# Masked keys as null keys, two normalisations moved to GpSimd, output weight centred: a fused decoder layer on one core

## The chip, the cores and the metric

One core of a Trainium2 chip. The metric is the device time of one execution in microseconds. The program is hand-scheduled: each engine has its own instruction stream, and the order between engines is made of semaphores alone. TensorE does the matmuls, VectorE (DVE in the profile) and ScalarE (ACT) read PSUM and SBUF, GpSimd (POOL) reads SBUF only and issues the indirect DMAs, SyncE (SP) issues the others.

## What is computed

One post-norm decoder layer over 64 sequences of 128 tokens of width 128. `mask` is all ones in the data, but the kernel must honour it.

```python
x = LN(x + self_attention(x))                 # one head, causal
# cross-attention: 16 heads of 64, context [64, 120, 96], a null key and value in front
q = (LN(x) * g_norm) @ Wq ; k, v = split(context @ Wkv)
k = concat([null_k, k]) ; v = concat([null_v, v])
sim = where(full_mask, q k^T / 8, -max)
out = softmax(sim) @ v @ Wout
x = LN(x + LN(out) * g_out)
# mixture of experts: 8 experts, top 2, capacity 2560 rows, gelu(inp) * gate
x = LN(x + moe(x))
```

## The kernel before

The 64 sequences are worked in 16 groups of 4 (GB = 4, NG = 16); step k = 0..3 of a group is the cross-attention of one sequence, and each step has two halves of 8 heads (HH = 8). The software pipeline is three deep: in a step, TensorE makes the scores of the present sequence (`score`), turns and weighs the probabilities of the one before (`turn_probs`, `weigh`, flag p), and multiplies the output weight for it or the one before that (`combine`, flag q). Group 0 and 1 and the last are written out, the others are a loop (`all_groups`).

One half-step goes round the engines. TensorE writes scores of 8 heads by 121 keys into two PSUM banks (`ps_s`), VectorE takes the maximum (`top`, L946) and subtracts it (`shifted`, L949), ScalarE takes the exponential (`P`, L700), VectorE sums and inverts (`sum_probs`, L956, L958), GpSimd multiplies by the reciprocal (`norm_probs`, L528), and a step later TensorE turns the result through PSUM (L1207), ScalarE copies it (`PT`, L652), TensorE multiplies by V (L1309) and ScalarE copies the result (`OT`). The scores of a half wait for the `shifted` of the half before it, as there is one `ps_s`. The V matmuls of a step wait for the OT copy.

The mask enters on TensorE: in every half-step a pair of bfloat16 matmuls, one for each bank, first writes 0 or a large negative number into all 968 columns (`mask_scores`, L1290: the selector `sel` of GpSimd picks the sequence's row of `mask_b`), and the 16 score matmuls add to it. The null key is column 120 of `kT`, written once.

In step 3 the next group is prepared. GpSimd runs norm_probs, `self_rstd` (variance to reciprocal root), `split_ctx` (the context in a high and a low float32r part, L459 and L462), then rs_o for the output normalisation, norm_probs again, two scatters, `select` and `self_scale`. VectorE normalises x1 (`self_apply`, L916). TensorE turns x1, starts the projections of k from the split context (`project`, parts 0 and 1, L1211 to L1213), and then does the rest of them, 16 parts in all. The self-attention of the next group is spread over steps 0 to 2.

The output of the cross-attention stands in `ps_w` bank W. VectorE takes its mean and variance (`out_stats`, L1014, L1016), forms (value - mean) * g_out (`centred`, L1018), GpSimd forms rs_o (L498, L499), and `out_residual` (L1029) adds x1; after the fourth sequence VectorE normalises x2 (`out_apply`, L1047). The routing (`route_top2`, `route_ranks`, `route_slots`) runs on VectorE with 128x8 to 128x64 operands; GpSimd scatters token rows into expert slots (`scatter`, L534). After the last group TensorE is kept busy by idle matmuls (`spin`, L1481), then come the experts (40 tiles of 512 rows) and the last normalisation.

At the start SyncE loads the weights, the first group's inputs and, as the tenth to thirteenth transfer, the mask and the null key. GpSimd writes constants and splits the first context in between.

Lines that the change touches: L307 to L325 (loads), L356 (context load), L459 to L481 (GpSimd set-up), L498, L576 and after (GpSimd's group), L870 to L940 (VectorE set-up), L956 to L1009, L1012 to L1050, L1211, L1290.

## Time and profile before

| what | value |
| --- | --- |
| time, median of 3 runs | 1259.18 us (1256.08 to 1260.95) |
| profiled execution, its own time | 1259.79 us |
| span of the profiled execution | 1257.8 us |
| mean granted TensorE clock | 0.969 |
| PE busy | 1160.7 us (92%) |
| DVE busy | 951.2 us (76%) |
| POOL busy | 734.5 us (58%) |
| ACT busy | 714.5 us (57%) |
| PE's longest waits in the group loop, in total | 4.7 us for PT of ACT |

How to read it: set-up runs to about 31 us, the sixteen groups to about 955, routing and the wait for the last scattered rows to 985, the experts to about 1200, the last normalisation to the end. One group takes 58.1 us (the self-attention's first matmul of two groups starts at 500.66 and 558.80). "Busy" is a union of instruction times; matmuls overlap, so the distance from one start to the next tells what a matmul costs.

### The profile page before, as it was taken

Reading aid. Unit: us, or ns where it says so; the run is one execution under the profiler, and the core shown is the slowest. Engines: PE = TensorE matmul, PEld = TensorE weight load, DVE = VectorE, ACT = ScalarE, POOL = GpSimd, SP = SyncE. Lnnn points to the kernel's source line nnn. Section 1 sums busy time; section 2 is a strip of 40 time slices with the busy share of each in tenths; the row PEclk is TensorE's granted clock in tenths of the full one; section 3 lists DMA queues with packets and bytes.
Section 4 is the critical chain, followed back from the end, with each engine's and each line's share of the span. In section 5 each row is a group of like instructions: output and inputs, shape, how many; then the busy total and the mean of one; then the engine's idle time right before and its main releaser. Section 6 shows DMA issues by size and latency. Waiting matters only on the chain.

```text
span 1257.8 us, 28612 instructions
## 1 busy us (share of the span) xinstructions
PE 1160.7 (92%) x9880; PEld 980.6 (78%) x9880; DVE 951.2 (76%) x2200; ACT 714.5 (57%) x1134; POOL 734.5 (58%) x818
## 2 busy tenths in 40 slices
PE   6999999999999999999999999999998899999910
PEld 4888888888888888888888888888875588887810
DVE  3768787878778787878787877878786277776747
ACT  4666666666666666666666666666653133333316
POOL 5344475647464565647474646556566277777756
PEclk8999999999999999999999999999998899999965
DMA  7560210101010000101010101000001223332348
GB/s 250 215 182 26 74 42 13 42 15 35 17 31 25 23 29 18 38 10 44 17 35 13 35 17 31 25 23 21 5 22 37 64 88 102 91 90 79 95 139 278
DMA packets 62187, 76.62 MB, mean 61 GB/s; under 512 B 8538, under 2 KB 44387, under 8 KB 62144
## 3 DMA queue, kind: packets, MB, share of 16 engines
q1 hardware_dynamic: 52928, 59.06, 15.3%
q0 software_dynamic: 9216, 17.01, 4.1%
q8 instruction: 25, 0.41, 0.1%
q14 instruction: 18, 0.15, 0.0%
HBM read 35.73 MB, written 42.39 MB: 62 GB/s over the span
## 4 chain that ended last, share of the span: by engine, by line
PE 69%; DVE 13%; issue 8%; POOL 5%; DMA 3%; ACT 2%; DVEq 0%; POOLq 0%; ACTq 0%; SPq 0%
PE ps_work L1323 9%; PE ps_turned L1207 8%; PE ps_values L1309 8%; PE ps_scores L1295 6%; PE ps_values L1211 4%; PE ps_work L1211 3%; POOL result_rows L624 3%; PE ps_values L1213 3%; PE ps_values L1212 3%; PE ps_scores L1552 3%; PE ps_work L1213 3%; PE ps_work L1212 3%; PE ps_turned L1211 2%; PE ps_scores L1290 2%; PE ps_turned L1212 2%
## 5 line engine op out<-in xcount | busy, mean ns | idle before, releaser
L528 POOL TENSOR_TENSOR P<-P,rec 128x968 f32<-128x968 f32 x128 | 230.9, 1804 | 172.8 <-DVE rec L958 171.8
L946 DVE TENSOR_REDUCE top<-ps_scores 128x8 f32<-128x968 f32 x128 | 147.7, 1154 | 77.0 <-PE ps_scores L1295 73.7
L624 POOL DMA_INDIRECT result_rows<-kT,qT x160 | 157.3, 983 | 74.8 <-issue 47.6
L700 ACT ACTIVATE P<-shifted,rn 128x968 f32<-128x968 f32 x128 | 140.8, 1100 | 84.8 <-DVE shifted L949 84.5
L534 POOL DMA_INDIRECT routed_rows<-routed,slot x120 | 124.5, 1038 | 88.7 <-DVE slot L1005 55.3
L956 DVE TENSOR_REDUCE total<-P 128x8 f32<-128x968 f32 x128 | 147.9, 1156 | 28.9 <-ACT P L700 25.4
L949 DVE TENSOR_TENSOR shifted<-ps_scores,top 128x968 f32<-128x968 f32 x128 | 149.3, 1166 | 5.5
L1309 PE MATMUL ps_values<-PT,V 121*64 121x128 f32 x2048 | 143.4, 280 | 5.0 <-ACT PT L652 4.7
L1207 PE MATMUL ps_turned<-ident,P 128*121 128x128 f32 x1024 | 143.8, 283 | 1.9 <-POOL P L528 1.8
L652 ACT ACTIVATE PT<-ps_turned 121x1024 f32<-121x1024 f32 x128 | 130.3, 1018 | 19.8 <-PE ps_turned L1207 16.3
L1207 PEld LDWEIGHTS ps_turned<-ident,P 128*121 128x121 f32 x1024 | 121.6, 183 | 22.5 <-issue 18.3
L1295 PEld LDWEIGHTS ps_scores<-kT,qT 64*128 64x128 f32 x2048 | 135.5, 188 | 2.1
L1295 PE MATMUL ps_scores<-kT,qT 64*128 64x121 f32 x2048 | 134.2, 270 | 0.0
L1309 PEld LDWEIGHTS ps_values<-PT,V 121*64 121x64 f32 x2048 | 108.9, 136 | 28.8 <-issue 10.2
L1323 PEld LDWEIGHTS ps_work<-wout_sb,OT 128*128 128x128 f32 x1024 | 125.5, 193 | 6.6 <-ACT OT L652 0.9
L1323 PE MATMUL ps_work<-wout_sb,OT 128*128 128x128 f32 x1024 | 126.3, 277 | 0.7 <-ACT OT L652 0.7
L652 ACT ACTIVATE V<-ps_values 120x1024 f32<-120x1024 f32 x64 | 65.6, 1024 | 76.6 <-PE ps_values L1213 76.6
L652 ACT ACTIVATE OT<-ps_values 128x512 f32<-128x512 f32 x128 | 75.0, 586 | 46.4 <-PE ps_values L1309 46.4
L831 ACT ACTIVATE qT<-ps_values 128x1024 f32<-128x1024 f32 x40 | 41.1, 1027 | 99.3 <-PE ps_values L1213 99.3
L498 POOL TENSOR_SCALAR lne_o<-mv_o 128x1 f32<-128x1 f32 x64 | 14.9, 233 | 134.0 <-DVE mv_o L1016 134.0
L1552 PE MATMUL ps_scores<-w_e,kT 128*128 128x128 f32 x640 | 77.9, 275 | 0.5 <-DVE kT L1148 0.5
L1148 DVE TENSOR_TENSOR kT<-qT,ps_work 128x1024 f32<-128x1024 f32 x40 | 48.8, 1220 | 35.1 <-PE ps_work L1213 35.1
(235 smaller groups left out, 2425.4 us busy)
## 6 DMA issues: line engine op xcount, KB each, us to landing
routed_rows<-unused SPq DMA_DIRECT2D x20, 524.0 KB, 6.6
qT<-routed_rows SPq DMA_DIRECT2D x40, 262.0 KB, 2.7
qT<-result_rows SPq DMA_DIRECT2D x16, 512.0 KB, 4.6
xT<-in_xT_dram SPq DMA_DIRECT2D x16, 256.0 KB, 2.6
x_raw<-in_x_dram SPq DMA_DIRECT2D x16, 256.0 KB, 2.7
result_rows<-zeros SPq DMA_DIRECT2D x8, 512.0 KB, 6.7
result_rows<-x SPq DMA_DIRECT2D x16, 256.0 KB, 2.3
out_dram<-P SPq DMA_DIRECT2D x16, 256.0 KB, 3.7
```

The lines of the kernel that those rows point to most:

```text
L528: pool.tensor_tensor(part, part, rec[half][:].unsqueeze(2).broadcast_to([T, HH, KEYS]), ALU.mult).then_inc(s["probs_normed"], 1)
L534: pool.indirect_dma_start(out=xs_d, out_offset=bass.IndirectOffsetOnAxis(ap=(slot if rows is routed else slot_last)[:, j, b:b + 1], axis=0 ...
L624: pool.indirect_dma_start(out=ys_d, out_offset=bass.IndirectOffsetOnAxis(ap=xg[u % RING][:, r, D:D + 1].bitcast(I32), axis=0), in_=yg[u % ...
L652: return nc.scalar.activation(dst, src, ACT.Copy, **kw)
L700: nc.scalar.activation(P[k % 2][:, HH * half:HH * (half + 1), :].rearrange("p h j -> p (h j)"), shifted[half][:].rearrange("p b h j -> p ( ...
L946: chain.link(v.tensor_reduce(top[:], scores, AX_X, ALU.max))
L949: v.tensor_tensor(shifted[half][:], scores, top[:].unsqueeze(3).broadcast_to([T, 2, HB, KEYS]), ALU.subtract).then_inc(s["shifted_done"], 1)
L956: chain.link(v.tensor_reduce(total[half][:], part, AX_X, ALU.add))
L1207: return nc.tensor.transpose(dst, src, ident[:rows, :rows])
L1295: last = mm(ps_s[:, b, KEYS * i:KEYS * (i + 1)], qT[E * b:E * (b + 1), HB * half + i, k, :], kT[E * b:E * (b + 1), HB * half + i, k, :], s ...
L1309: last = mm(ps_v[E * (i % 2):E * (i % 2 + 1), half, T * (i // 2):T * (i // 2 + 1)], V[par][:, HH * half + i, :], PT[:, HB * (i % 2) + i // ...
L1323: last = mm(ps_w[:, W, 0:D], OT[:, j, :], wout_sb[:, j, :], start=(j == 0), stop=(j == 7))
```

## The change

Four things are changed together.

1. A masked key becomes a copy of the null key. The context gets a 97th row and a 121st column per sequence: the row is 1 for a hidden key and in the null column, and the key weight gets the null key as its 97th row. GpSimd multiplies the context by the mask (`ctx_masked`), so that a hidden key is projected to the null key. The scores are then made with no mask under them. The sum of the probabilities is corrected: it adds (minus the number of hidden keys) times the null column. Two small tables, valid and hidden, go from VectorE to device memory and are read back for every group.
2. GpSimd applies the normalisations of x1 (`self_apply`) and x2 (`out_apply`), four tensor_scalars of 128x128 each, in place of VectorE.
3. The output weight is centred once (`centre_wout`), so that the product has mean zero. `out_stats` becomes `out_scale` (one multiplication by g_out on VectorE), and the sum of squares comes from ScalarE (`square_out`).
4. The routing keeps running slots rather than counts (`taken` starts at the expert's first slot), which saves three small VectorE operations per group.

The spins before the experts are 62 for 58, and six are added behind the first turned rows.

```diff
-            def mask_scores(k):
-                for b in range(2):
-                    mm(ps_s[:, b, 0:HB * KEYS]..., sel[E * b:E * (b + 1), k, :],
-                       mask_b[...], start=True, stop=False)
...
-                              kT[...], start=False, stop=(i == HB - 1))
+                              kT[...], start=True, stop=True)
...
             def split_ctx(g):
-                pool.wait_ge(s["ctx_in"], g * 16 + 16)
+                pool.wait_ge(s["ctx_in"], g * 48 + 48)
+                alone(pool)
+                pool.tensor_tensor(ctxT[:C, :, 0:S2], ctxT[:C, :, 0:S2], valid[:], ALU.mult).then_inc(s["ctx_masked"], 1)
+                pool.wait_ge(s["ctx_masked"], g + 1)
                 alone(pool)
                 pool.tensor_copy(ctxT_hi[:], ctxT[:]).then_inc(s["ctx_hi_set"], 1)
...
+            def self_apply(g):
+                pool.wait_ge(s["x1_rstd"], g + 1)
+                wait(pool, s["x1_saved"], g)
+                wait(pool, s["x1T_done"], g)
+                wait(pool, s["r2_done"], GB * (g - 1) + 1)
+                alone(pool)
+                for b in range(GB):
+                    last = pool.tensor_scalar(x1[:, b, :], r1[:, b, :], mv1[:, b, 0:1], rs1[:, b:b + 1],
+                                              ALU.subtract, ALU.mult)
+                last.then_inc(s["x1_done"], 1)
...
                     if k == 3 and more(g):
                         self_rstd(g + 1)
+                        self_apply(g + 1)
                         pool.wait_ge(s["v_done"], GB * g + GB)
                         split_ctx(g + 1)
...
                     if k == 1 and routes(g):
                         pool.wait_ge(s["r2_var"], g)
                         rsqrt(rs2[:], mv2[:, :, 1], lne2[:]).then_inc(s["x2_rstd"], 1)
+                        out_apply(g)
...
-                        pool.wait_ge(s["scores_done"], 2 * GB * (g + 1))
-                        select(g + 1)
...
+            def square_out(n):
+                act.wait_ge(s["out_scaled"], n)
+                wait(act, s["out_rstd"], n - 1)
+                nc.scalar.activation(squares[:], ps_w[:, W, 0:D], ACT.Square, accum_out=sq_o[:]).then_inc(s["out_var"], 1)
...
+                    if q:
+                        square_out(GB * g + (k - 1))
                     if p:
                         keep_OT(cnt, 0)
...
             def sum_probs(m, par, half, b):
                 chain.link(v.tensor_reduce(total[half][:], part, AX_X, ALU.add))
+                chain.link(v.scalar_tensor_tensor(total[half][:], part[:, :, S2], group_hidden[:, b:b + 1], total[half][:],
+                                                  ALU.mult, ALU.add))
...
-                chain.link(v.bn_stats(st_o[:], ps_w[:, W, 0:D]))
-                v.bn_aggr(mv_o[:], st_o[:]).then_inc(s["out_var"], 1)
-                v.scalar_tensor_tensor(centred[:], ps_w[:, W, 0:D], mv_o[:, 0:1], g_out_bc[:], ALU.subtract,
-                                       ALU.mult).then_inc(s["out_centred"], 1)
+                v.tensor_tensor(scaled[:], ps_w[:, W, 0:D], g_out_bc[:], ALU.mult).then_inc(s["out_scaled"], 1)
...
+            sp.wait_ge(s["mask_set"], 1)
+            sp.dma_start(valid_d, mask_f[:]).then_inc(s["masks_out"], 16)
+            sp.dma_start(hidden_d, hide_f[:]).then_inc(s["masks_out"], 16)
...
+            sp.wait_ge(s["masks_out"], 16 * 2)
+            load_masks(0)
...
+            def centre_wout():
+                dve.wait_ge(s["wout_in"], 16)
+                chain.link(v.tensor_reduce(wmean[:], wout_sb[:], AX_X, ALU.add))
+                chain.link(v.tensor_scalar(wmean[:], wmean[:], -1.0 / D, None, ALU.mult))
+                v.tensor_tensor(wout_sb[:], wout_sb[:], wmean[:].unsqueeze(2).broadcast_to([128, H * E // 128, D]),
+                                ALU.add).then_inc(s["wout_set"], 1)
...
-            spin(58)
+            spin(62)
...
             turn_rows(0, 0)
+            spin(6)
```

## Rows read from the trace of the kernel before

**Rows 1.** windows: stretch in us, its length, busy us (instructions) by engine, clock, DMA

```profile
500.00:558.00 58.00, 57.63 (x534) 49.11 (x532) 47.44 (x107) 37.88 (x61) 34.01 (x37) 1.00 0.09 26
...
987.00:994.00 7.00, 6.37 (x17) 4.74 (x17) 1.24 (x2) 1.52 (x2) 0.00 (x0) 0.55 0.06 22
```

**Rows 2.** groups of instructions by line: xcount | busy, mean ns | idle before

```profile
L1290 PE MATMUL ps_scores<-mask_b,sel 64*128 64x484 bf16 x256 | 48.7, 376 | 2.1 <-DVE shifted L949 1.0 <-ACT qT L652 0.9
...
L528 POOL TENSOR_TENSOR P<-P,rec 128x968 f32<-128x968 f32 x128 | 230.9, 1804 | 172.8 <-DVE rec L958 171.8
...
L462 POOL TENSOR_TENSOR ctxT_lo<-ctxT,ctxT_hi 96x480 fp32r<-96x480 f32 x16 | 19.3, 1206 | 2.9 <-POOL ctxT_hi L459 2.9
...
L576 POOL COPY x_late<-x 128x384 f32<-128x384 f32 x16 | 8.4, 523 | 0.0
...
L498 POOL TENSOR_SCALAR lne<-mv 128x4 f32<-128x4 f32 x15 | 3.5, 233 | 0.0
```

**Rows 3.** timeline, TensorE, one period: start us, length us, line, [idle before]

```profile
504.70 0.38 PE L1290 MATMUL ps_scores<-mask_b,sel 64*128 64x484 bf16 x2
...
504.92 1.05 PE L1295 MATMUL ps_scores<-kT,qT 64*128 64x121 f32 x16
...
509.17 1.06 PE L1226 MATMUL ps_work<-xT,sA 128*128 128x128 f32 x8
...
517.86 0.50 PE L1211 MATMUL ps_values<-wv_hi,ctxT_hi 96*120 96x512 f32 x1
...
538.00 0.48 PE L1211 MATMUL ps_turned<-ctxT_hi,wk_hi 96*128 96x480 f32 x1
```

**Rows 4.** timeline, VectorE, the same period

```profile
505.14 0.16 DVE L1005 SCALAR_TENSOR_TENSOR slot<-over,slot_f 128x8 int32<-128x8 f32 x1
...
509.37 0.30 DVE L1014 BATCH_NORM_STATS2 st_o<-ps_work 128x6 f32<-128x128 f32 x1 [0.16 <-PE ps_work L1323]
...
510.03 0.35 DVE L1018 SCALAR_TENSOR_TENSOR centred<-ps_work,mv_o,g_out_bc 128x128 f32<-128x128 f32 x1
...
510.30 0.68 DVE L882 TENSOR_TENSOR sS<-ps_work,causal 128x512 f32<-128x512 f32 x1
...
525.52 1.17 DVE L946 TENSOR_REDUCE top<-ps_scores 128x8 f32<-128x968 f32 x1 [0.36 <-PE ps_scores L1295]
...
530.26 0.20 DVE L958 RECIPROCAL rec<-total 128x8 f32<-128x8 f32 x1
...
538.75 1.25 DVE L1029 SCALAR_TENSOR_TENSOR r<-centred,rs_o,x_late 128x128 f32<-128x128 f32 x1
```

**Rows 5.** timeline, ScalarE, the same period

```profile
511.79 0.39 ACT L663 ACTIVATE sP<-sS,s_nmax 128x128 f32<-128x128 f32 x1
...
512.08 0.19 ACT L663 ACTIVATION_READ_ACCUMULATOR sP<-sS,s_nmax 128x1 f32 x1
...
517.23 0.58 ACT L652 ACTIVATE OT<-ps_values 128x512 f32<-128x512 f32 x1
```

**Rows 6.** timeline, GpSimd, the same period

```profile
530.65 1.79 POOL L528 TENSOR_TENSOR P<-P,rec 128x968 f32<-128x968 f32 x1 [1.35 <-DVE rec L958]
...
534.50 1.21 POOL L462 TENSOR_TENSOR ctxT_lo<-ctxT,ctxT_hi 96x480 fp32r<-96x480 f32 x1 [0.18 <-POOL ctxT_hi L459]
```

**Rows 7.** timeline, TensorE, set-up

```profile
10.87 0.47 PE L1211 MATMUL ps_turned<-ctxT_hi,wk_hi 96*128 96x480 f32 x1
...
14.47 0.63 PE L1207 MATMUL ps_work<-ident,sP 128*128 128x128 f32 x4 [1.39 <-ACT sP L663]
```

**Rows 8.** DMA issues: xcount, KB each, median us to landing

```profile
ctxT<-in_ctxT_dram SPq DMA_DIRECT2D x16, 180.0 KB, 2.3
...
mask_u<-in_mask_dram SPq DMA_DIRECT2D x2, 7.5 KB, 4.7
```

**Rows 9.** timeline, TensorE, start of the experts

```profile
985.00 0.66 PE L1207 MATMUL ps_turned<-ident,qT 128*128 128x128 f32 x4 [1.07 <-DMA qT<-routed_rows]
...
987.16 0.77 PE L1211 MATMUL ps_values<-xgT_hi,w_hi 128*128 128x512 f32 x1 [1.50 <-DVE xgT_lo L1122]
```

More of the change, by code:

```diff
@@ L472, in _ @@
                                fill=MASKED, base=0, channel_multiplier=1).then_inc(s["causal_set"], 1)
-            chain.link(pool.memset(neg_half[:], -0.5))
-            chain.link(pool.memset(mask_b[:], 0.0))
-            chain.link(pool.memset(ident_b[:], 0.0))
-            for half in range(2):
-                chain.link(pool.affine_select(out=ident_b[:], in_=ident_b[:], pattern=[[-1, B]], compare_op=ALU.not_equal,
-                                              fill=1.0, base=-B * half, channel_multiplier=1))
             chain.link(pool.memset(zeros[:], 0.0))
-            chain.link(pool.memset(unused[:], 0.0))
-            pool.memset(taken[:], 0.0).then_inc(s["zero_set"], 1)
-            split_ctx(0)
-            select(0)
+            pool.memset(unused[:], 0.0).then_inc(s["zero_set"], 1)
             for t in (before, ones_b):
@@ L529, in norm_probs, with out_apply @@
                                    ALU.mult).then_inc(s["probs_normed"], 1)
+            def out_apply(g):
+                pool.wait_ge(s["x2_rstd"], g)
+                if not isinstance(g, int) or g >= 2:
+                    pool.wait_ge(s["rows_laid"], g - 1)
+                    pool.wait_ge(s["x2_saved"], g * 16 - 16)
+                    pool.wait_ge(s["x2T_done"], g - 1)
+                alone(pool)
+                for b in range(GB):
+                    last = pool.tensor_scalar(x2[:, b, :], r2[:, b, :], mv2[:, b, 0:1], rs2[:, b:b + 1],
+                                              ALU.subtract, ALU.mult)
+                last.then_inc(s["x2_done"], 1)
             def scatter(b, rows=routed):
@@ L866, in _ @@
             v = nc.vector
+            dve.wait_ge(s["mask_in"], 16)
+            chain.link(v.tensor_copy(mask_f[:], mask_u8[:]))
+            v.tensor_scalar(hide_f[:], mask_f[:], -1.0, 1.0, ALU.mult, ALU.add).then_inc(s["mask_set"], 1)
             dve.wait_ge(s["zero_set"], 1)
@@ L992, in route_slots @@
                 dve.wait_ge(s["rows_laid"], g)
-                chain.link(v.tensor_scalar(gate[:, 0, of], ex[:, of], 1.0, None, ALU.add))
+                chain.link(v.tensor_scalar(gate[:, of], ex[:, of], 1.0, None, ALU.add))
+                chain.link(v.tensor_tensor(over[:, of], pos[:, of], limit[:].unsqueeze(1).broadcast_to([T, n, X]), ALU.is_ge))
+                v.reciprocal(rows[:, 0, of, D + 1], gate[:, of])
+                chain.link(v.scalar_tensor_tensor(pos[:, of], over[:, of], float(SKIP), pos[:, of], ALU.mult, ALU.add))
@@ L999, in route_slots @@
-                v.tensor_scalar(first[:, :, of], r12[:, :, of], -float(CAP), float(X * CAP), ALU.mult, ALU.add)
-                chain.link(v.tensor_scalar(over[:, :, of], place[:, :, of], float(CAP), None, ALU.is_ge))
-                chain.link(v.tensor_tensor(slot_f[:, :, of], first[:, :, of], place[:, :, of], ALU.add))
-                v.tensor_scalar(rows[:, :, of, D + 1], gate[:, :, of], 1.0, None, ALU.mult)
-                v.tensor_scalar(rows[:, :, of, D].bitcast(I32), result_row[:, :, of], 1.0, None, ALU.mult)
@@ L1028, in out_residual @@
                 j = (k + 2) % GB
-                v.scalar_tensor_tensor(r2[:, j, :], centred[:], rs_o[:, 0:1], res, ALU.mult,
+                v.scalar_tensor_tensor(r2[:, j, :], scaled[:], rs_o[:, 0:1], res, ALU.mult,
                                        ALU.add).then_inc(s["r2_done"], 1)
@@ L1392, in group @@
                     if q:
[L1393 removed]
+                        wait(pe, s["out_var"], done - 2)
+                        if k == 2 and isinstance(g, int) and g == 0:
+                            pe.wait_ge(s["wout_set"], 1)
                         combine()
```

189 lines of the change are left out of this document (94 added, 95 removed).

## The prediction

> **What bounds the kernel now.** I read the stretches first: in a 58.00 us stretch of the group loop TensorE is busy 57.63 us, VectorE 47.44, ScalarE 37.88, GpSimd 34.01 [rows 1]. The reader should see that there is hardly an idle TensorE in it, so a matmul taken away is worth its issue distance, but only until another chain comes last. That "until" decides this case. I therefore read the timelines of one group, engine by engine, and took the distance between each thing TensorE waits for and the moment it wants it. Four steps k = 0..3 make a group, each with two halves of the heads; after step 3 come the projections of the next group, in which VectorE catches up. Fifteen such transitions carry the time.
>
> **The mask matmuls go.** A pair starts at 504.70 and the scores behind it at 504.92 [rows 3]: 0.22 us, eight times per group (1.76 us), 128 times in all, 28.2 us. The group in the rows shows the pair as 0.38 us long [rows 3] and the group of all 256 as 48.7 us busy [rows 2]; that is pipelined overlap, and the distance is what counts. The four extra columns per context of the projections (484 for 480) are under 1% of those matmuls: nothing.
>
> **What VectorE loses and gains.** Per step the statistics of the output go: 509.37 to the start of `centred` at 510.03, 0.66 us [rows 4]; `scaled` takes `centred`'s place at the same price. Per half one small scalar_tensor_tensor comes (the null column times the hidden count): 0.16 us on 128x8 [rows 4] and about 0.04 of chain, 0.20. The two normalisations leave. So VectorE has less to do, but in a relay what counts is the stretch of it that the next engine waits for, so I followed a group through.
>
> **The walk through a group.** All shifts are against the old group, counted from its first mask pair.
> - Step 1: by its self-attention scores three pairs are gone, -0.66. They end at 509.17 + 1.06 = 510.23 and the masking `sS` starts at 510.30, straight behind `centred` [rows 3, 4]. Without the statistics `sS` waits for the matmuls, so it moves by -0.66 too. The sum behind it, then the added 0.20: reciprocal, residual, max and shift of step 1 move by -0.46.
> - Step 2: the V matmuls start at 517.86, the copy of OT ended at 517.23 + 0.58 = 517.81 [rows 3, 5]. OT stands behind the exp of that shift. So TensorE, which could be 1.10 early (five pairs), is 0.46 early: the rest is absorbed here.
> - Step 2, second half: one more pair, -0.68. VectorE waited 0.36 us for these scores [rows 4], so it is synchronous here and moves by -0.68; behind it stands one added 0.20: the reciprocal that started at 530.26 [rows 4] moves by -0.48.
> - GpSimd then runs, without a pause worth the name, norm_probs, self_rstd, the context split: 530.65 to 534.50 + 1.21 = 535.71, 5.06 us [rows 6]. TensorE wants the split context at 538.00 [rows 3]: 2.29 us to spare.
> - Into exactly this chain the change puts x1's four tensor_scalars and the masking multiply. One tensor_scalar of 128x4 costs 0.233 and a copy of 128x384 0.523 [rows 2]; on the line between them 128x128 costs 0.33, four in a row about 1.25 with the hand-over. The multiply is the twin of L462, 1.21 us, and its wait that of the split, 0.18 [rows 2, 6]: 1.39. Together 2.65. The ends: 4 x 0.23 and 0.75 (a one-source multiply, at about the copy's price) give 1.7; 4 x 0.52 and L528's 1.80 + 0.18 [rows 2] give 4.1. I take 2.65, since both terms have a near twin.
> - So the split ends at 535.71 - 0.48 + 2.65 = 537.88, and TensorE, which would arrive at 538.00 - 0.68 - 0.44 = 536.88 (two more pairs), waits about 1 us and starts the projections at 537.93. **Gain per group: 0.07 us of 1.76.** Fifteen transitions: -1 us. At the ends it is -1.1 x 15 = -16 (TensorE's arrival is the limit) and +1.4 x 15 = +21.
> - The last group has no projections: -1.1 us.
>
> **Other edits in the loop.** x1 itself is ready sooner than before, as GpSimd takes no turn behind VectorE; x2's normalisation stands on GpSimd in step 1 ahead of a scatter and norm_probs, at the same price of 1.25 us; the timelines show more than that to spare before TensorE turns those probabilities, and if it were not there each group would lose the difference. The square on ScalarE costs about 0.39 + 0.19 us [rows 5], and waits for `scaled`; behind it are queued the OT copy and the next PT copy. In steps 0 to 2 it runs while the weighting matmuls still fill OT. In step 3 it pushes PT back by some 0.4 us, under the wait for the context: TensorE's wait for the context covers it. `select` goes from GpSimd, off the chain. All these I cost at nothing; without the 1 us wait the one in step 3 would cost 0.3 us per group.
>
> **A rule on moving such work.** The Trainium skill, "GPSIMD Engine Reference", section "Engine selection", says that a two-input elementwise operation is about half as fast on GpSimd as on VectorE, and one with one input near line rate. The multiply's twin agrees: 1.21 us for 480 elements. By the rule alone the move of x1's normalisation would be cheap, and by the walk it still costs all its time.
>
> **Set-up.** The context split used to let TensorE project at 10.87, and the turn of sP followed at 14.47 [rows 7]. Now it needs the mask loaded, two stores to memory and two loads back: two hops more, one behind the other. A landing takes 2.3 us for a context and 4.7 for the old small mask loads in the set-up's traffic [rows 8]; I take 3.3. Issues: stores leave at about 5.5 us, are there at 8.9, loads leave by 9.7, are there at 13; GpSimd then needs 1.4 + 1.8 = 3.2, so projecting starts at 16.2, and sP is turned behind three projections at 18.3: **+4 us** (+2 to +7 with hops of 2.3 and 4.7). Centring the output weight on VectorE in the first step, two passes over 1024 columns, each a little over the 1.17 us of the 968 columns in `top` [rows 4], 2.6 us in all, two thirds of it under idle time: +0.8.
>
> **Tail.** TensorE's clock was at 0.55 from 987 to 994 [rows 1], after gaps of 1.07 and 1.50 us [rows 9]. The longer spin and the new spin(6) fill these gaps. The stretch holds 6.37 us of TensorE work at the lower level (1.2 GHz) [rows 1], which takes about half at 2.4 GHz: -2.5 us if the clock stays, 0 if not. The routing has three small VectorE operations less, but GpSimd's row of scatters ends the phase: nothing.
>
> **Sum.** -1 (15 x 0.07) - 1.1 + 4 + 0.8 - 2.5 = +0.2 on the profiled execution's 1259.8 us, which is 0.6 above the median of the runs: about **1260 us**.
>
> **Rivals.**
> 1. *GpSimd is shorter than I say*, or the context is ready without being waited for: for it speaks that my stretch is a sum of twins and that 1 us is all there is to find. Then each group gains up to 1.1: 1260 - 15 = 1245. Full 28 us would need VectorE's relay in step 1 shorter as well; the OT row speaks against it.
> 2. *A collision on what VectorE and GpSimd share (slower).* In step 3 the residual took 1.25 us, though `centred` on as many elements took 0.35 [rows 4], and it ended with GpSimd's norm_probs of that moment; so it is in fifteen residuals, those of step 3. Elsewhere rs_o was ready before the reciprocal, and VectorE's residual came ahead of norm_probs. Now rs_o comes by way of ScalarE's square. In step 2 both start from the end of the exp: rs_o is there after the square (0.39 + 0.19 less overlap [rows 5]) and GpSimd's two small operations, about 0.9, so after 1.35 us; the reciprocal ends after the sum's 1.17, the added 0.20 and its own 0.20 [rows 4], 1.6 us: 0.25 apart. If the square comes over 0.25 us later than I say, GpSimd starts norm_probs first and the residual waits 1.80 us [rows 2]; VectorE was to be 0.5 us ahead of the next scores, so it is 1.3 us late, and with it GpSimd's chain: 15 x 1.3 = +20, 1280 us. The Trainium skill, same page, section "Key points", names contention with VectorE instructions that have two SBUF inputs; that is this residual, and it is the new small one on the sums too.
> 3. *GpSimd's operations dearer* (0.45 each, for instance as two pointer scalars read): +0.5 per group, 1268.
> 4. *The mask does not leave the path*: not possible, the instructions are gone.
>
> **How the numbers follow.** Forecast, 1253 to 1266: 0.48. Rival 1, 1243 to 1253: 0.24. Rival 2: 0.12. Rival 3 and a set-up at its dear end: 0.16. For 8 in 10: from 1246 to 1275, which leaves out half of rival 2 and a third of rival 1. A measurement of this kernel can tell about 0.5%, 6.3 us, from no change. So faster 0.24, same 0.48, slower 0.28.
>
> **What the profile after would show.** TensorE waits about 1 us before the first projection of each group (`ps_turned` from `ctxT_hi`), released by GpSimd's ctxT_lo; GpSimd goes from norm_probs to ctxT_lo in 7.7 us for 5.06; tensor_scalars of x1 take 0.33 each; the first projection starts near 16 us; granted clock 1.0 near the experts' start; the residual takes over 1 us in step 3 only. The forecast is wrong if TensorE does not wait there, if the residual is long in step 2, or if the four tensor_scalars together are far from 1.25 us.

## The result: 9% slower, and the profile after

The changed kernel takes **1371.89 us** (median of 4 runs, 1368.1 to 1380.33) against 1259.09 us; the ratio is 1.091, 95% interval 1.088 to 1.094. The forecast was 1260 (1246 to 1275): it missed by 112 us, on the slower side and far outside its range. The profiled execution took 1368.1 us, with a span of 1366.2; the mean granted clock fell from 0.969 to 0.940.

First, where the time sits. I took the start of the first scores block of each group (in before, of its mask pair for the first): the set-up up to the first of them grew from 31.5 to 40.5 us (+9.0), the fifteen periods between them from 868 to 969 us (+101), and from ScalarE's first copy for the experts to the end 272.1 us became 269.2 (-2.9). So the loop has nearly all of it. A period was 58.14 us; now it is 63.45 or 66.5, mostly in turns. The windows of after, one period of the shorter kind, a stretch of a longer one, and the start of the experts (columns as in [rows 1]):

```profile
556.40:619.90 63.50, 57.42 (x517) 48.51 (x516) 47.18 (x97) 39.18 (x69) 39.93 (x45) 1.00 0.09 27
...
541.00:547.80 6.80, 6.80 (x23) 5.06 (x22) 5.74 (x11) 2.58 (x5) 5.94 (x8) 0.50 0.27 74
...
1097.00:1104.00 7.00, 5.91 (x33) 4.30 (x32) 2.51 (x3) 2.22 (x3) 0.00 (x0) 1.00 0.23 82
```

In [rows 1] TensorE idled 0.37 us in 58; here it idles 6.1 us in 63.5. In the second row it never idles and runs at 0.50, the 1.2 GHz level. The third answers to the second of [rows 1]: there the clock is up now. What TensorE waits for, over the whole run (what waits, what releases it, us in all, times, longest):

```profile
PE ps_turned L1259 <- POOL ctxT_lo L482: 28.3, 14, 5.4
PE ps_turned L1255 <- POOL P L551: 18.2, 18, 1.9
PE ps_scores L1339 <- DVE shifted L991: 15.1, 15, 1.1
PE ps_work L1255 <- POOL x L532: 14.0, 10, 4.8
```

The longest of the first row (5.4) and of the fourth (4.8) are in the set-up; in the loop the context is waited for 13 times, 1.4 to 2.0 us each. Three of these four hang on GpSimd. Its timeline in that period shows why (start us, length us; the rows answer to [rows 6]):

```profile
580.59 3.13 POOL L563 TENSOR_SCALAR x<-r,mv,rs 128x128 f32<-128x128 f32 x4 [0.33 <-POOL rs L509]
583.91 1.12 POOL L570 DMA_INDIRECT routed_rows<-routed,slot  x1 [0.18 <-issue]
...
586.32 1.81 POOL L551 TENSOR_TENSOR P<-P,rec 128x968 f32<-128x968 f32 x1
...
588.50 0.57 POOL L509 TENSOR_TENSOR rs_o<-lne_o,neg_half 128x1 f32<-128x1 f32 x1
589.05 1.79 POOL L551 TENSOR_TENSOR P<-P,rec 128x968 f32<-128x968 f32 x1
...
597.16 1.80 POOL L551 TENSOR_TENSOR P<-P,rec 128x968 f32<-128x968 f32 x1 [3.28 <-DVE rec L1007]
...
599.32 1.05 POOL L509 TENSOR_TENSOR rs<-lnt,neg_half 128x4 f32<-128x4 f32 x1
600.76 3.13 POOL L532 TENSOR_SCALAR x<-r,mv,rs 128x128 f32<-128x128 f32 x4 [0.38 <-POOL rs L509]
603.86 1.11 POOL L476 TENSOR_TENSOR ctxT<-ctxT,valid 96x480 f32<-96x480 f32 x1
605.14 0.59 POOL L479 CAST ctxT_hi<-ctxT 97x484 fp32r<-97x484 f32 x1 [0.17 <-POOL ctxT L476]
605.91 1.20 POOL L482 TENSOR_TENSOR ctxT_lo<-ctxT,ctxT_hi 97x484 fp32r<-97x484 f32 x1 [0.18 <-POOL ctxT_hi L479]
```

Four tensor_scalars take **3.13 us**, 0.78 each, where the prediction had 1.25 and 0.33. From norm_probs to ctxT_lo the chain takes 9.95 us (597.16 to 607.11), where it was 5.06 and was to be 7.7. And x2's four stand ahead of two scatters and norm_probs: the reciprocal for the norm_probs of 586.32 had ended at 582.92, so that one is 3.4 us late. VectorE in the same period, whose last row answers to the residual in [rows 4]:

```profile
582.72 0.20 DVE L1007 RECIPROCAL rec<-total 128x8 f32<-128x8 f32 x1
...
587.55 0.62 DVE L1004 SCALAR_TENSOR_TENSOR total<-P,group_hidden,total 128x8 f32<-128x8 f32 x1
...
589.26 1.74 DVE L1078 SCALAR_TENSOR_TENSOR r<-scaled,rs_o,x 128x128 f32<-128x128 f32 x1 [0.85 <-POOL rs_o L509]
...
608.08 1.88 DVE L1078 SCALAR_TENSOR_TENSOR r<-scaled,rs_o,x_late 128x128 f32<-128x128 f32 x1 [2.06 <-POOL rs_o L509]
```

The residual of step 2 starts at 589.26, behind the norm_probs of 589.05, and ends 0.16 us after it: 1.74 us instead of 0.35. So it is in 14 of the 16 groups. That is rival 2, with 0.12 of the chances, and it came about by another cause than it named. TensorE shows the four places where the period stretches; the last row is the one of 538.00 in [rows 3]:

```profile
588.19 1.13 PE L1255 MATMUL ps_turned<-ident,P 128*121 128x128 f32 x8 [1.08 <-POOL P L551]
...
594.20 1.16 PE L1339 MATMUL ps_scores<-kT,qT 64*128 64x121 f32 x16 [1.11 <-DVE shifted L991]
...
604.03 0.63 PE L1255 MATMUL ps_work<-ident,x 128*128 128x128 f32 x4 [0.97 <-POOL x L532]
...
607.17 0.49 PE L1259 MATMUL ps_turned<-ctxT_hi,wk_hi 97*128 97x484 f32 x1 [1.92 <-POOL ctxT_lo L482]
```

### The profile page after: what moved, and what is told of

The parts are those of the page before. It is cut to its first block, busy times and chain, and to the rows that moved or that the text cites. A ratio compares the mean times of both kernels' runs of the same rounds, so it can differ in the third digit from the quotient of the medians.

```text
span 1366.2 us, 28385 instructions
## 1 busy us (share of the span) xinstructions
PE 1192.1 (87%) x9635; PEld 997.4 (73%) x9635; DVE 949.9 (70%) x2048; ACT 736.5 (54%) x1262; POOL 832.7 (61%) x941
## 4 chain that ended last, share of the span: by engine, by line
PE 43%; POOL 19%; issue 17%; DVE 16%; DMA 2%; ACT 1%; POOLq 1%; SPq 0%; DVEq 0%; ACTq 0%
POOL result_rows L660 5%; PE ps_work L1367 5%; PE ps_scores L1339 4%; PE ps_turned L1255 4%; PE ps_values L1353 4%; DVE total L1003 3%; PE ps_work L1259 3%; PE ps_turned L1259 3%; POOL x L532 3%; PE ps_work L1260 2%; PE ps_work L1261 2%; PE ps_turned L1261 2%; PE ps_turned L1260 2%; DVE top L988 2%; POOL routed_rows L570 2%
## 5 line engine op out<-in xcount | busy, mean ns | idle before, releaser
L1003 DVE TENSOR_REDUCE total<-P 128x8 f32<-128x968 f32 x128 | 148.2, 1158 | 61.2 <-ACT P L736 58.9
L1339 PE MATMUL ps_scores<-kT,qT 64*128 64x121 f32 x2048 | 148.0, 284 | 16.3 <-DVE shifted L991 15.1
L1255 PE MATMUL ps_turned<-ident,P 128*121 128x128 f32 x1024 | 143.8, 283 | 18.2 <-POOL P L551 18.2
L1353 PE MATMUL ps_values<-PT,V 121*64 121x128 f32 x2048 | 147.3, 285 | 5.6 <-ACT PT L688 5.3
L1339 PEld LDWEIGHTS ps_scores<-kT,qT 64*128 64x128 f32 x2048 | 124.3, 187 | 34.1 <-DVE shifted L991 19.2
L1367 PEld LDWEIGHTS ps_work<-wout_sb,OT 128*128 128x128 f32 x1024 | 130.7, 200 | 7.8 <-ACT OT L688 1.3
L1367 PE MATMUL ps_work<-wout_sb,OT 128*128 128x128 f32 x1024 | 130.7, 283 | 0.9 <-ACT OT L688 0.9
L688 ACT ACTIVATE V<-ps_values 120x1024 f32<-120x1024 f32 x64 | 65.6, 1024 | 81.4 <-PE ps_values L1261 81.4
L508 POOL TENSOR_SCALAR lne_o<-sq_o 128x1 f32<-128x1 f32 x64 | 12.1, 189 | 114.8 <-ACT squares L754 111.9
L1591 PEld LDWEIGHTS ps_scores<-w_e,kT 128*128 128x128 f32 x640 | 74.6, 192 | 1.2 <-DVE kT L1196 1.1
```

The costliest lines, as they stand in the source:

```text
L688: return nc.scalar.activation(dst, src, ACT.Copy, **kw)
L1003: chain.link(v.tensor_reduce(total[half][:], part, AX_X, ALU.add))
L1255: return nc.tensor.transpose(dst, src, ident[:rows, :rows])
L1339: last = mm(ps_s[:, b, KEYS * i:KEYS * (i + 1)], qT[E * b:E * (b + 1), HB * half + i, k, :], kT[E * b:E * (b + 1), HB * half + i, k, :], s ...
L1353: last = mm(ps_v[E * (i % 2):E * (i % 2 + 1), half, T * (i // 2):T * (i // 2 + 1)], V[par][:, HH * half + i, :], PT[:, HB * (i % 2) + i // ...
L1367: last = mm(ps_w[:, W, 0:D], OT[:, j, :], wout_sb[:, j, :], start=(j == 0), stop=(j == 7))
```

## The experiments

| kernel | us | ratio to before, 95% | period, us |
| --- | --- | --- | --- |
| before | 1259.09 | | 58.14 |
| changed | 1371.89 | 1.088 to 1.094 | 63.45 and 66.5 |
| e1, both normalisations on VectorE | 1258.01 | 0.9989 to 1.0011 | 57.90 |
| e2, x1's on VectorE | 1312.63 | 1.0400 to 1.0457 | 60.37 and 63.6 |
| e3, x2's on VectorE | 1355.72 | 1.0729 to 1.0813 | 61 to 65.3 |
| e4, constants for pointers | 1353.95 | 1.0722 to 1.0792 | 62 to 65.2 |
| e5, other forms | 1349.81, one run | | 60.3 to 65.0 |
| e6, fillers | 1347.66 | 1.0668 to 1.0738 | 63.45 mostly |
| e7, before without pairs | 1249.15 | 0.9895 to 0.9942 | 57.54 |
| e8, e1 and OT first | 1256.72 | 0.9973 to 0.9993 | 57.77 |
| e9, e8 and direct first masks | 1253.25 | 0.9954 to 0.9979 | 57.77 |
| e10, e1 without the correction | 1275.53 | 1.0129 to 1.0160 | 58.73 and 60.3 |
| e11, e10 and one residual later | 1284.64 | 1.0192 to 1.0223 | 58.9 and 60.5 |
| e12, e9 and two residuals later | 1269.33 | 1.0068 to 1.0102 | 58.58 |

e4, e5, e7, e10 and e11 leave out part of the computation, which is named with each.

**e1 to e3: which part costs.** The applies go back to VectorE, where they stood; the rest of the change stays.

```diff
-                        self_apply(g + 1)          # GpSimd, step 3
-                        out_apply(g)               # GpSimd, step 1
+                    if k == 3 and more(g):         # VectorE
+                        self_apply(g + 1)
+                    if k == 2 and routes(g):       # VectorE
+                        out_apply(g)
```

> The changed kernel with both normalisations (x1 and x2) back on VectorE, in their old places; all else as changed. Theory A (the price of GpSimd's tensor_scalars, 0.78 us each and 3.13 for four, is what made the kernel slower): a group falls from 63.5 us to 57 to 58, and the whole to 1245 to 1260 us. Theory B (the detour of the sum of squares over ScalarE brings rs_o late, and VectorE's residual then collides with norm_probs in step 2): the collision stays without the applies, some 1.3 us per group over the old 58.1, 1275 to 1285 us. Theory C (the masking multiply in front of the context split is the cause): TensorE still waits over 1 us for the split context in each group, 1265 us or more.

> Only x1's normalisation is back on VectorE; x2's stays on GpSimd in step 1. Theory A: x2's four operations push norm_probs of step 1 behind the turn that wants it (1.08 us of waiting in the changed kernel) and through it rs_o and the residual of step 2 (1.1 us): 2 to 3 us per group over the kernel with both on VectorE, 1275 to 1295 us. Theory B: no difference to the kernel with both on VectorE, within 5 us.

> Only x2's normalisation is back on VectorE; x1's stays on GpSimd in step 3 before the context split. Theory A: TensorE waits about 3 us per group there (for x1 and for the context), 1290 to 1310 us. Theory B: no wait for x1 or the context beyond 1 us, the residual of step 2 takes over 1 us, within 5 us of the changed kernel.

With both back the time is 1258.01 us, the same as before: **the two moved normalisations are the whole loss**, 114 us. Alone, x2's move costs 54.6 us (e2 minus e1) and x1's 97.7 (e3 minus e1): both are dearer than their theories A had it (1275 to 1295 and 1290 to 1310 us), and the two prices together, 152 us, are more than the loss. The periods at full clock do add up: 60.37 in e2 and 60.96 in e3 are 2.47 and 3.06 us above e1's 57.90, together 5.53, and the 63.45 of the changed kernel is 5.55 above. What doesn't add up is the clock. Over the fifteen periods it was 1.00 in e1, and less in e2 and in e3 (stretch, its length, busy us by engine, clock):

```profile
36.49:952.69 916.20, 869.39 (x7640) 736.93 (x7640) 711.28 (x1475) 585.90 (x1013) 537.86 (x588) 0.98 0.13 41
```

```profile
39.90:1002.40 962.50, 903.08 (x7640) 759.41 (x7640) 686.29 (x1471) 589.28 (x1013) 539.48 (x592) 0.93 0.12 38
```

In the changed kernel it was 0.96. The half-clock stretches of these loops are 37.5, 126.3 and 85.3 us long in all: x1's move alone brings more of them than both moves together. In e1 none of the 16 residuals of step 2 is long, so the square on ScalarE does not by itself bring the collision; in e2 15 of 16 are long (1.74 us), in e3 none. So it is x2's apply on GpSimd that brings it: it makes rs_o late. TensorE's waits, rows of e1, e2 and e3 in this order:

```profile
PE ps_values L1269 <- ACT OT L685: 7.8, 17, 0.5
```

```profile
PE ps_turned L1264 <- POOL P L550: 18.2, 18, 1.9
PE ps_scores L1348 <- DVE shifted L997: 16.4, 16, 1.3
```

```profile
PE ps_turned L1260 <- POOL ctxT_lo L482: 33.5, 16, 4.6
PE ps_work L1256 <- POOL x L532: 20.4, 16, 4.8
```

The four waits of after split cleanly: the probabilities and shifted belong to x2's apply, x1 and the context to x1's.

**e4 and e5: what such an operation costs.** e4 puts constants where the pointers to mean and rstd stood, which leaves out both normalisations; e5 leaves one arithmetic step in x1's, so that its scaling is left out, and writes x2's, complete, as two tensor_tensors over 128x512.

```diff
-  pool.tensor_scalar(x1[:, b, :], r1[:, b, :], mv1[:, b, 0:1], rs1[:, b:b + 1], ALU.subtract, ALU.mult)
+  pool.tensor_scalar(x1[:, b, :], r1[:, b, :], 0.0, 1.0, ALU.subtract, ALU.mult)                 # e4
+  pool.tensor_scalar(x1[:, b, :], r1[:, b, :], mv1[:, b, 0:1], None, ALU.subtract)               # e5
+  pool.tensor_tensor(x2[:], r2[:], mv2[:, :, 0:1].broadcast_to([T, GB, D]), ALU.subtract)        # e5
+  pool.tensor_tensor(x2[:], x2[:], rs2[:].unsqueeze(2).broadcast_to([T, GB, D]), ALU.mult)       # e5
```

> The changed kernel with both normalisations on GpSimd, but with constants (subtract 0, multiply by 1) in place of the per-partition mean and reciprocal root, so x1 and x2 stay unnormalised: this leaves out that part of the computation. If the per-partition scalars are what is dear, one operation takes about 0.33 us (as on the line between 128x4 and the 128x384 copy) and the kernel comes to 1250 to 1270 us. If it is the two arithmetic steps, it stays at 0.78 us and about 1370 us.

> The changed kernel with both normalisations on GpSimd in other forms. x1's is four tensor_scalars of one arithmetic step (subtract the mean, one pointer; the scaling by rstd is left out, so x1 is centred only); x2's is complete, as two tensor_tensors of 128x512 with the statistics broadcast. Measured so far: 783 ns with two steps and two pointers, 632 ns with two steps and constants, 1107 ns for the mask multiply of 96x480 tensor_tensor. Theory 'GpSimd pays for every arithmetic step of a tensor_scalar': x1's falls to about 0.35 to 0.45 each (four: 1.4 to 1.8 us instead of 3.13). Theory 'a tensor_scalar over 128 columns costs what it costs': it stays at 0.6 to 0.78. For x2 both expect 2 x 1.1 to 1.25 = 2.2 to 2.5 us, if a broadcast operand costs nothing; 3.6 us (2 x 1.8) if it is priced like the probabilities' product of 968 columns per element with broadcast. Time: 1340 to 1365 by the first theory, near 1365 by the second.

GpSimd's groups in e4 (xcount | busy us, mean ns), then x1's and x2's operations in e5's timeline:

```profile
L532 POOL TENSOR_SCALAR x<-r 128x128 f32<-128x128 f32 x64 | 39.7, 638 | 5.3 <-POOL rs L509 5.3
```

```profile
589.73 2.36 POOL L532 TENSOR_SCALAR x<-r,mv 128x128 f32<-128x128 f32 x4 [0.38 <-POOL rs L509]
...
635.33 1.04 POOL L561 TENSOR_TENSOR x<-r,mv 128x512 f32<-128x512 f32 x1 [0.38 <-POOL rs L509]
636.45 1.04 POOL L562 TENSOR_TENSOR x<-x,rs 128x512 f32<-128x512 f32 x1
```

Two steps with pointers cost 0.78 us, two with constants 0.63 to 0.64, one with a pointer 0.60. So the two pointers make 0.15 us of the price and the second step next to nothing: a tensor_scalar on 128x128 costs 0.6 us or more here in every form tried. In e4 neither price held that had been named (0.33 and 0.78), nor either time; in e5 the first theory falls by the price of the operation, though one run can't tell the two by the time. A tensor_tensor of four times as many elements costs 1.04, so the whole normalisation is 2.08 us as two of them, against 3.13. It would still be 2.08 us in step 3's chain, where by the walk of the prediction (2.29 - 0.64 - 1.39) about 0.26 us was left to spare.

**e6: the clock.** Eight matmuls that nothing reads, ahead of the wait for the context.

```diff
+                            for _ in range(8):
+                                mm(bank(0)[:, 0:512], wk_hi[:, 0:128], wk_lo[:, 0:512], start=True, stop=True)
                             pe.wait_ge(s["ctxT_split"], g + 2)
```

> The changed kernel with eight extra matmuls of 512 columns ahead of TensorE's wait for ctxT_lo in step 3 (into the bank that the first projection overwrites; nothing that is used is changed). They take 8 x 0.23 = 1.8 us, and the wait they fill was 2.0 us on average (28.3 us in 14). Theory 'the half-clock stretches follow TensorE's idling there': they vanish from the loop, every period is 63.4 to 63.6, seven periods lose 3.0 us each, and the time is 1371.9 - 21 = 1351 (1345 to 1355); if the fillers delay the projection somewhat, up to 4 us more. Theory 'the half clock comes from elsewhere (all of the group's waits together, or the load)': half-clock stretches stay, periods alternate as before, and the time is 1370 to 1376.

1347.66 us, 24.2 less, and most periods are 63.45 to 63.85, also those that had been 66.5 (two are 65.4). Work was added to the bounding engine, the waits for P, shifted and x are as they were, and the kernel became faster: **24 us of the loss are clock, brought on by the waits.** The half-clock stretches of the loop shrank from 85.3 us in all to 23.9, in five places; they did not vanish, as the theory had it. Nor is the wait for the context their only source. In the changed kernel eight of the fourteen stretches begin within 1.5 us of such a wait. The other six begin 1.8 to 2.8 us behind step 2's wait for `shifted`, some 10 us ahead of the context's place. And e2, where TensorE never waits for the context in the loop, has 37.5 us of them. Why one group gets such a stretch and the next one doesn't stays open. One that follows the context: the wait of 1.92 us ended at 540.64, and from 541.0 to 547.8 the clock stood at 0.50. TensorE's rows at that spot, whose matmuls go from 0.22 to 0.40 us apart:

```profile
540.64 0.49 PE L1259 MATMUL ps_turned<-ctxT_hi,wk_hi 97*128 97x484 f32 x1 [1.92 <-POOL ctxT_lo L482]
...
545.09 0.60 PE L1261 MATMUL ps_work<-ctxT_lo,wk_hi 97*128 97x484 f32 x1
545.49 0.61 PE L1259 MATMUL ps_work<-ctxT_hi,wk_hi 97*128 97x484 f32 x1
...
548.11 0.38 PE L1260 MATMUL ps_turned<-ctxT_hi,wk_lo 97*128 97x484 f32 x1
```

**e7: what a mask pair is worth.** The kernel before, without its pairs: hidden keys are then not masked.

```diff
-                        mask_scores(k)
-                              kT[...], start=False, stop=(i == HB - 1))
+                              kT[...], start=True, stop=True)
```

> The kernel before with the 128 mask pairs taken away and nothing else (masked keys are not masked: that part is left out; the select and its semaphore stay). The prediction's price is 0.22 us per pair on TensorE's path, 8 per group: 1.76 us per group, 28.2 us in all, of which it kept 1.1 per group: by it the period falls from 58.14 to about 57.0 and the time to 1241 (1230 to 1245). The rival, read from the traces since: a scores block takes 0.977 us behind a pair and 1.086 us without one, because the pair hid the change of operands, so a pair is worth 0.11 us, 0.88 per group; with some of that going into waits (OT before V, sP) the period is 57.3 to 57.8 and the time 1247 to 1254.

The period falls by 0.60 us, not by 1.1 or 1.76. First TensorE in before, a pair and what follows it, then the same place without:

```profile
499.46 0.38 PE L1290 MATMUL ps_scores<-mask_b,sel 64*128 64x484 bf16 x2
499.68 1.05 PE L1295 MATMUL ps_scores<-kT,qT 64*128 64x121 f32 x16
500.66 1.13 PE L1218 MATMUL ps_work<-xT,wqk 128*128 128x512 f32 x2
```

```profile
494.64 1.16 PE L1295 MATMUL ps_scores<-kT,qT 64*128 64x121 f32 x16
495.72 1.13 PE L1218 MATMUL ps_work<-xT,wqk 128*128 128x512 f32 x2
```

With the pair the place takes 1.20 us, without it 1.08 to 1.09: the scores behind a pair started 0.11 us faster than they do behind the turned probabilities. A pair is worth **0.11 us on the path, half of the 0.22 of the issue distance**, 0.88 per group; of that 0.27 turns into waits for OT and sP (TensorE's idle time per group goes from 0.37 to 0.64). Why the scores run 0.11 us longer without the pair, no run shows.

**e8: the wait for OT.** In e1 TensorE waits 0.46 us for OT before V in step 2, the place where the walk had its first absorption (0.64 us of 1.10).

```diff
+                    if p and k == 1:
+                        keep_OT(cnt, 1)
                     if c and not (k == 3 and more(g)):
                         exp_half(cnt, k, 1)
-                    if p:
+                    if p and k != 1:
                         keep_OT(cnt, 1)
```

> The changed kernel with both normalisations back on VectorE (1258.0, period 57.90) and, in step 1 only, ScalarE's copy of the second half's values (OT) ahead of the second exponential instead of behind it. Theory: what absorbs the loop's gain there is TensorE's wait of 0.46 to 0.5 us for OT before V in step 2, in 15 groups (7.8 us in all), which ends only because OT is queued behind an exponential that waits for shifted; with the copy ahead the wait is gone, the period is 57.4 to 57.5 and the time 1250 to 1252. Rival: VectorE's chain of step 2 (top, shifted) is what bounds there, so the wait moves one block on: period 57.8 to 57.9, time 1256 to 1258.

The wait is gone, and the period falls by 0.13 us only. Waits of 0.2 us each for shifted and for the self-attention's residual, later in step 2, take its place: the rival held for the larger part.

**e9: the set-up.** The first group's masks come as bytes straight from the input, widened by VectorE.

```diff
+            sp.dma_start(mask_g0[...], mask[0:GB]....broadcast_to([C + 1, GB * S2]))
-            sp.wait_ge(s["masks_out"], 16 * 2)
-            load_masks(0)
+            v.tensor_copy(valid[:], mask_g0[:C])
+            v.tensor_scalar(ctxT[C:C + 1, :, 0:S2], mask_g0[C:C + 1], -1.0, 1.0, ALU.mult, ALU.add)
```

> The kernel of the run before last change (both normalisations on VectorE, OT copied first in step 1; 1256.7 us, first scores at 36.6) with the first group's masks loaded straight from the input as bytes, and widened by VectorE, instead of waiting for the two copies that go to memory and back; the copies for the other groups are written behind the first loads. Theory 'the set-up's extra 5.2 to 6.2 us are the round trip': the mask multiply of group 0 starts at about 7.7 us instead of 12.95, TensorE's first projection at about 12.0 instead of 17.0, first scores at 31.5 to 33, time 1251.5 (1250 to 1253), faster than the kernel before (1258.6) by 0.5%. Rival: the loads that now stand ahead of the first context (bytes broadcast to 97 partitions) land late or the set-up's half clock costs it again: first scores at 34 to 36, time 1254 to 1256.

First scores at 33.2 us instead of 36.6, and 3.5 us off the time of e8, its base: between the theory and its rival. GpSimd's multiply, in the changed kernel and in e9:

```profile
13.46 1.11 POOL L476 TENSOR_TENSOR ctxT<-ctxT,valid 96x480 f32<-96x480 f32 x1 [5.82 <-DMA ctxT<-hidden_keys]
```

```profile
8.70 1.11 POOL L480 TENSOR_TENSOR ctxT<-ctxT,valid 96x480 f32<-96x480 f32 x1 [0.75 <-DMA ctxT<-in_ctxT_dram]
```

The round trip was 3.4 of e8's 5.2 us. The result, complete and 0.33% below before, is the fastest complete kernel of the series; about half a per cent is what the chip can tell, and its interval (0.9954 to 0.9979) lies near that edge.

**e10 to e12: the neighbour of a tie.** e10 takes the small correction of the totals out of e1, so hidden keys still count in the totals.

```diff
-                chain.link(v.scalar_tensor_tensor(total[half][:], part[:, :, S2], group_hidden[:, b:b + 1], ...))
```

> The changed kernel with both normalisations back on VectorE (1258.0, period 57.90) and without the scalar_tensor_tensor that takes the masked keys' copies out of each total (that correction is left out; 0.227 us, eight per group). Theory: the 0.36 us by which its period stands above that of the kernel before without mask pairs (57.54) is this instruction on VectorE's chain in step 1 (total, correction, reciprocal, residual, top, shifted): without it the period is 57.5 to 57.6 and the time 1252 to 1254. Rival: it lies in TensorE's own longer projections (97 rows, 484 columns) and in ScalarE's squares: period 57.75 to 57.9, time 1256 to 1258.

Neither theory: **128 instructions of 0.23 us fewer, and 17.5 us slower.** VectorE and GpSimd in e10, then in e1:

```profile
415.97 0.20 DVE L1010 RECIPROCAL rec<-total 128x8 f32<-128x8 f32 x1
416.46 1.85 DVE L1081 SCALAR_TENSOR_TENSOR r<-scaled,rs_o,x 128x128 f32<-128x128 f32 x1 [0.28 <-POOL rs_o L509]
```

```profile
415.70 0.57 POOL L509 TENSOR_TENSOR rs_o<-lne_o,neg_half 128x1 f32<-128x1 f32 x1
416.35 1.80 POOL L550 TENSOR_TENSOR P<-P,rec 128x968 f32<-128x968 f32 x1
```

```profile
413.14 0.20 DVE L1012 RECIPROCAL rec<-total 128x8 f32<-128x8 f32 x1
413.37 0.35 DVE L1083 SCALAR_TENSOR_TENSOR r<-scaled,rs_o,x 128x128 f32<-128x128 f32 x1
```

```profile
412.60 0.57 POOL L509 TENSOR_TENSOR rs_o<-lne_o,neg_half 128x1 f32<-128x1 f32 x1
413.52 1.87 POOL L550 TENSOR_TENSOR P<-P,rec 128x968 f32<-128x968 f32 x1 [0.35 <-DVE rec L1012]
```

In e1 the reciprocal ends last (413.34, rs_o 413.17): the residual goes first, GpSimd 0.15 us later. In e10 the reciprocal is earlier (416.17) and rs_o ends last (416.27): GpSimd goes on at once with norm_probs, VectorE gets the word 0.19 us after rs_o, 0.11 behind it, and the residual lasts until norm_probs is over. Who ends last decides, and in e1 the margin is 0.17 us. It happens in 13 of 16 groups. The kernel loses 1.17 us per group in all (17.5 / 15), where rival 2 had put 1.3: TensorE waits 12.6 us in all for `shifted`, for 0.7 in e1, and five periods have a stretch at half clock, 17.1 us in all, for none.

e11 puts the residual of step 2 behind the second shift of its step in e10; e12 does that in steps 1 and 2 of e9.

```diff
-                    if q and not last_step:
+                    late = last_step or k in (2,)          # e12: (1, 2)
+                    if q and not late:
                         out_residual(g, k)
                     if c:
                         shift(c, cnt, 1, p)
-                    if q and last_step:
+                    if q and late:
                         out_residual(g, k)
```

> The kernel without the correction (1275.5 us, periods 58.73 and 60.3; the correction is left out here too) with the residual of step 2 moved behind the second shift of its step on VectorE. There 13 of the 16 residuals took 1.85 us instead of 0.35: VectorE waited 0.3 us for rs_o, GpSimd went from rs_o straight on to norm_probs, and the residual started 0.10 us behind it and ended 0.15 us behind its end. Theory 'this overlap is the whole of its loss': behind top and shifted (2.3 us) norm_probs (1.8 us) is over, the residual takes 0.31 to 0.35, half-clock stretches go, the period is 57.4 to 57.6 and the time 1251 to 1254. Rival: the loss lies in the waits for shifted themselves, or the residual meets another GpSimd instruction in its new place: period above 58, time above 1260.

> The complete kernel with the first masks loaded directly (1253.25 us, period 57.77, nothing left out) and the residuals of steps 1 and 2 behind the second shift of their steps on VectorE. Theory: VectorE's chain total, correction, reciprocal, residual with its statistics (0.9 us), top, shifted is what TensorE waits for at the scores of steps 2 and 3 (3.1 us in 15) and, through the exponential, at the probabilities; with the residual behind it the period is 57.3 to 57.5 and the time 1247 to 1250. Rival: the copies and exponentials of ScalarE and norm_probs of GpSimd bound there just as well, or a late residual holds up x2 (its variance stands ahead of rs2 and x2's normalisation in step 2): period 57.7 or more, time 1252 to 1258.

Neither theory held, and neither rival had it whole. In e11 (which leaves the correction out too) the residual takes 0.39 us and meets nothing, and the wait for `shifted` falls from 12.6 to 1.6 us, so that wait was the overlap's. But the self-attention's residual now stands behind it, and the gate's matmuls, which write to the bank that it reads, wait for that:

```profile
PE ps_work L1370 <- DVE r L940: 18.4, 14, 1.5
```

In e12, at 1269.33 us above its rival's 1252 to 1258 as well, two things come together. The same wait for the self-attention's residual is there, 9.0 us in all. And the late residual of step 1 holds up GpSimd, which waits for its variance before rs2, two scatters and norm_probs: norm_probs starts 1.93 us behind its reciprocal (527.15), where in e9 it is 0.19. So at 529.08 it falls on x2's normalisation on VectorE, which has kept its place behind the second `shifted` and starts at 529.34:

```profile
529.34 1.68 DVE L1109 TENSOR_SCALAR x<-r,mv,rs 128x128 f32<-128x128 f32 x1
```

```profile
525.25 0.19 POOL L512 TENSOR_SCALAR lne<-mv 128x4 f32<-128x4 f32 x1 [1.71 <-DVE mv L1096]
...
529.08 1.84 POOL L554 TENSOR_TENSOR P<-P,rec 128x968 f32<-128x968 f32 x1
```

TensorE's wait for the probabilities is 11.0 us there, for 2.2 in e9. Since e11 brought in a new wait of 1.3 us per group, how much of e10's loss is the overlap alone stays open; that it is there, and in which groups, is in the rows.

## Why the prediction was wrong, step by step

- **"4 tensor_scalars about 1.25 us" failed**, and it was the step that counted. It lay on a line between a tensor_scalar of 128x4 and a copy of 128x384 [rows 2]; measured, 3.13 us. Even the dear end, 4 x 0.52, was too low. A copy and a four-column row did not tell what a tensor_scalar of 128 columns costs on this engine. Rival 3 (0.45 each, for two pointers read) had the direction; the pointers are 0.15 of it (e4). With 3.13 the walk itself gives a split at 539.8 and TensorE waiting 2.9 us, +1.8 per group, about 1288 for the sum (1260 + 15 x 1.88): above the range's end of 1275, and still far from 1372.
- **"x1 itself is ready sooner than before" failed**: TensorE waits about 1.0 us for it in nine groups (0.97 at 604.03), which the walk did not have at all.
- **"x2's normalisation ... I cost at nothing" failed.** The text put it at the same 1.25 us and named who would wait if the cover was gone, TensorE at the probabilities: it waits 1.08 us there per group. It did not follow the three things queued behind it on GpSimd (two scatters and norm_probs) on to rs_o. e2 prices it at 54.6 us. The price is the root here too. With x2's in 3.13 us TensorE's wait for the probabilities is 18.2 us in all and 14 residuals of step 2 are long; with 2.5 us (e4) it is 8.9 and 14, with 2.08 us (e5) 3.6 and 9, and on VectorE (e3) 2.2 and none. As an estimate from after's rows, with 1.25 us norm_probs would have ended at 586.25, before TensorE wanted it at 587.11, so the cover that the text spoke of was there for its own price; no run has that price.
- **Rival 2 had the right collision, place and size, and too small a chance.** It looked at the square on ScalarE; e1 shows that the square alone leaves 0.17 us of room (the text had 0.25). What used that up was x2's apply. The two risks stood in separate paragraphs, and were one. That a rival of the right size stood there was in part luck: its own cause did not come about. The Trainium skill, "GPSIMD Engine Reference", section "Key points", names contention with VectorE instructions of two SBUF inputs; the residual at 1.74 to 1.88 us in place of 0.35, and the correction at 0.62 in place of 0.23 in after, agree.
- **The clock was costed only in the tail.** The forecast had TensorE wait 1 us per group at full clock; the changed kernel waits 6.1, and e6 shows 24 us for the clock. New waits in the loop needed that term at least as a risk; it did not come each time (e12's loop waits too, and has one such stretch).
- **"A mask pair is 0.22 us" failed by half** (e7: 0.11). It hid in the forecast, since nearly all of the gain was said to be absorbed. The place of the first absorption, OT before V, was right (0.64 us by the walk, a wait of 0.46 measured); behind it more stood in line (e8).
- **Set-up: +9.0 us to the first scores against +4.** The projecting starts at 17.54 (forecast 16.2), the stores land in 2.8 us; GpSimd's first copy to `ctxT_hi` takes 1.36 us, for 0.58 in before; x1's four tensor_scalars take 3.13 us here too, where VectorE in e1 takes 1.11; and part of the set-up's projections ran at half clock, which the sum left out. In e1 the same distance is +6.2, of which 3.4 are the round trip (e9).
- **The multiply was right**: 1.11 and 0.17 for the hand-over, 1.28 against 1.39. **The tail was right**: -2.9 us against -2.5, and the clock is 1.00 where it was 0.55 (half of the 6.37 us that the text went by would be 3.2).
- The prediction also weighed a rule of the Trainium skill, "GPSIMD Engine Reference", section "Engine selection": two-input operations about half as fast on GpSimd, one-input ones near line rate. The first half agrees with the traces (1.11 us for 480 elements a partition, and 1.22 us for 1024 on VectorE in before's set-up). The second does not hold for the tensor_scalars here: 3.13 us for four on GpSimd, 1.11 for four on VectorE (e1). The measurement decides.

How the loss adds up, from the runs: 1371.9 is 113.9 above e1; about 24 of it is clock (e6). The other 90 are mostly 15 x 5.55 us of waits per period (63.45 against 57.90), 83 us, and 2.9 us of set-up; some 4 us are left over.

## What to carry to other kernels

Before moving work to another engine, find a row of the same operation on that engine at about that size; where there is none, take the price as unknown up to several times the guess, and see from which price on the chain would bound. Follow everything queued behind the moved instructions to the end, and look for two engines released by nearly the same event: a margin of 0.17 us there is worth more than a 0.23 us instruction saved. On an engine that never idles, price new waits twice, once as waits and once as clock, and price a removed matmul by the whole place with and without it, not by its issue distance.

## What had not been expected of the hardware

- GpSimd: tensor_scalar on 128x128 0.78 us (two steps, pointers), 0.64 (constants), 0.60 (one step); tensor_tensor on 128x512 with a broadcast operand 1.04.
- TensorE at half clock for up to 10.2 us at a time in loops with new waits, in some groups and not in others: 85.3 us in all in the changed kernel, 23.9 with unused matmuls in one of the waits (e6), none in before or e1.
- The waits of two changes added up (2.47 and 3.06 to 5.55 us a period), their half-clock stretches did not (37.5 and 126.3 to 85.3 us).
- A VectorE residual that starts 0.07 to 0.2 us behind GpSimd's norm_probs ends with it (1.74 to 1.88 us); one that starts 0.15 us ahead takes 0.35 us. The lead has to be about 0.05 us: in e5 nine residuals of step 2 started some 0.04 us ahead of norm_probs and took 2.0 us, those that started 0.05 us or more ahead took 0.35.
- The first scores matmuls behind a different kind of matmul cost 0.11 us more than behind a mask pair.
